# Two transformer layers with a mixture of experts: sorting of rows, loading of weights, norms and causal cut rearranged

### What is the reference?

```python
# attention of layer 1 (layer 0: the same with a window of 64 keys)
scores = jnp.where(causal, q @ k.T * D ** -0.5, -jnp.inf)
out = softmax(scores) @ v
# experts of layer 0: weights normalised by rows, the two best experts of each token
W1 = w1_v / maximum(sqrt(sum(w1_v ** 2, -1)), 1e-12) * w1_g      # H = 1024
W2 = w2_v / maximum(sqrt(sum(w2_v ** 2, -1)), 1e-12) * w2_g
for i in range(8):
    mask = any(top_idx == i)
    h = silu((z * mask) @ W1[i].T + b1[i])
    out += mask * (h @ W2[i].T + b2[i])
x = x + gate * out
# experts of layer 1: H = 512, gelu, no norms; the two outputs are weighted
x = x + gate * (z + w_a * expert_a(z) + w_b * expert_b(z))
```

### What was edited?

- **`moe_weights` is gone.** The weights come in jobs of 512 KB (32 in layer 0, 16 in layer 1) through a ring of 5 buffers: SP loads one, ACT makes the high half, DVE the low half. Five loads, four high and four low halves stand in `moe_route`, three jobs at the start of `moe_tiles`, and the rest between the groups of the first tiles, 4 jobs in a tile in layer 0 and 2 in layer 1. PE waits before each of the first 8 tiles until its expert's jobs are done; every expert now has at least one tile, so tile j never needs an expert after j. The ring lies in the buffer of `x` in layer 0, and in a buffer of its own in layer 1, where `x` stays on the chip.
- **Rows are gathered and scattered by the tiles.** `moe_input` stores the rows in token order (`z_d`). For each tile POOL issues two indirect gathers from `z_d` and two indirect scatters of the outputs to `y_d`, which has a row for each token and choice, and rows for padding. The loops over tiles are written out.
- **The route inverts the slot map** in four chunks of 16 columns of tokens: DVE forms two one-hot matrices (128 x 16 x 78 and 128 x 16 x 128), POOL and ACT each multiply the first by an index, and PE sums 16 products in PSUM. Nine small DVE operations turn that into the lists `src` and `dst`.
- **`moe_combine` reads plain rows**: 8 pieces of 2 x 512 KB by SP, and DVE operations of 1024 columns; in layer 1 ACT does the first weighting and issues the stores. In layer 0 five of the eight pieces of `x` are fetched at the end of `moe_tiles`.
- **Layer 0's norms are summed in the first attention**: in each of the 16 steps SP loads 1 MB of weights after the maxima are sent; POOL squares and adds (six operations of 1024 columns an expert, one of 512 and one of 256); DVE transposes and reduces in two turns in every second step. `moe_input` loads two scale vectors more, among them `w2_g` as 2048 elements of 4 bytes, forms the last sums by 20 small matmuls, and ACT and DVE make the scales ahead of the first rows.
- **The causal mask of layer 1's exponentials** is applied after them: POOL's `affine_select` sets to zero, for the 4 heads, those entries of the diagonal 128 x 128 piece of `a_probs` whose query lies before the key, once for each diagonal block, and the product with V waits for that. The 512 mask matmuls (L707) and the zero-filling DMAs are gone.

The diff, cut to the core:

```diff
+    def weight_load(self, sp, layer, q):
+        ring, src, _ = self.weight_job(layer, q)
+        if q >= RING:
+            sp.wait_ge(self.w_lo, q - RING + 1)
+        sp.dma_start(ring, src).then_inc(self.ring_in[q % RING], 16)
...
+    def weight_hi(self, act, layer, q):
+        ring, _, halves = self.weight_job(layer, q)
+        act.wait_ge(self.ring_in[q % RING], 16 * (q // RING) + 16)
+        self.nc.scalar.activation(halves[0], ring, ACT.Copy).then_inc(self.w_hi, 1)
...
+    def weight_lo(self, dve, layer, q):
+        ring, _, halves = self.weight_job(layer, q)
+        dve.wait_ge(self.w_hi, q + 1)
+        self.nc.vector.tensor_tensor(halves[1], ring, halves[0], ALU.subtract).then_inc(self.w_lo, 1)
...
+            def load_weights(sp, e, second, s):
+                sp.wait_ge(sq_done, 2 * s)
+                for i in range(2):
+                    if second:
+                        src = self.dram["L0_w2T"][bass.ds(e, 1), 512 * i:512 * i + 512, :].rearrange("a (m p) n -> p (a m) n", p=P)
+                        sp.dma_start(wst[:, i, :].rearrange("p (m n) -> p m n", n=D), src).then_inc(wst_in[i], 16)
+                    else:
+                        src = self.dram["L0_w1T"][bass.ds(e, 1), P * i:P * i + P, :].rearrange("a p n -> p (a n)")
+                        sp.dma_start(wst[:, i, :], src).then_inc(wst_in[i], 16)
...
+            def dve_turn(dve, e, half):
+                dve.wait_ge(sum1_ready, e + 1)
+                if 2 * e + half >= 2:
+                    dve.wait_ge(sum1_taken, 2 * e + half - 1)
+                nc.vector.transpose(wtr[:, half, :], wsq[:, 0, 512 * half:512 * half + 512]).then_inc(turned1, 1)
+                dve.wait_ge(turned1, 2 * e + half + 1)
+                src = wtr[:, half, :].rearrange("p (j r) -> p j r", r=32)
+                nc.vector.tensor_reduce(self.sums1[:, e, 16 * half:16 * half + 16], src, AX.X, ALU.add).then_inc(sum1_taken, 1)
...
+                    if NORM and s % 2 and kind == "st" and a in (3, 6):
+                        dve_turn(dve, s // 2, a // 6)
...
-                    for j in range(XT * ROWS // (A * P)):
-                        pool.wait_ge(pv_done, NV * (j + 1))
-                        dst = self.xs_d[layer][j * A * P:(j + 1) * A * P, :].rearrange("(a p) n -> p a n", p=P)
-                        pool.dma_start(dst, zero[:, :].unsqueeze(1).broadcast_to([P, A, 2 * D])).then_inc(self.zero_out, 16)
-                    pool.wait_ge(self.zero_out, 16 * (XT * ROWS // (A * P)) * (layer + 1))
...
+                            mult(wsq[:, 0, :], wst[:, 0, :], wst[:, 0, :]).then_inc(sq_done, 1)
...
+                            add(wsq[:, 0, :], wsq[:, 0, :], wsq[:, 1, :]).then_inc(sum1_ready, 1)
...
+                            add(self.s2[:, e, :], wsq[:, 1, 0:256], wsq[:, 1, 256:512]).then_inc(fold_ch, 1)
...
+                    for j in range(STEPS if layer else 0):
+                        for n, v in enumerate(diagonal):
+                            c, kb, q0, q1 = blocks[v]
+                            pool.wait_ge(exp_done, NE * j + last_u[v] + 1)
+                            tri = probs[:, (j * NV + v) % 2, :, q0:q0 + P]
+                            nc.gpsimd.affine_select(tri, tri, [[0, HG], [1, P]], ALU.is_ge, nothing, 0, -1).then_inc(cut_done, 1)
...
-                    if masked and layer:
-                        mm = nc.tensor.matmul(out[:, 0:P], self.ident_bf[:, :], mask[:, 1, :], start=False, stop=True, skip_group_check=True)
...
+                if v in diagonal:
+                    pe.wait_ge(cut_done, len(diagonal) * s + diagonal.index(v) + 1)
+                else:
+                    pe.wait_ge(exp_done, NE * s + last_u[v] + 1)
...
+                            sp.dma_start(g2[:, :, :], d["L0_ffn_w2_g"].rearrange("e (c p) -> p e c", p=P)).then_inc(small_in, 16)
...
+                        for e in range(EXPERTS):
+                            for c in range(DC):
+                                o = EXPERTS * self.NH + e * DC + c
+                                mm = nc.tensor.matmul(pnr[:, o:o + 1], self.s2[:, e, c * P:(c + 1) * P], ones[:, 0:1], start=True, stop=True, skip_group_check=True)
+                        mm.then_inc(sums_done, 1)
...
+                        sp.dma_start(self.z_d.rearrange("(p t) n -> p t n", t=TILES)[:, tb, :], self.zh[:, tb, :, :].rearrange("p t w d -> p t (w d)")).then_inc(self.z_out, 16)
...
+                        pool.wait_ge(a_hot, c + 1)
+                        nc.gpsimd.tensor_tensor(marks[c % 2][:, :, W:2 * W], hot_a[c % 2], iota[:, CH * c:CH * c + CH].unsqueeze(2).broadcast_to([P, CH, W]), ALU.mult).then_inc(by_tile, 1)
...
+                        nc.scalar.activation(marks[c % 2][:, :, 0:W], hot_a[c % 2], ACT.Copy, scale=pcol).then_inc(by_lane, 1)
...
+                        for n in range(CH):
+                            mm = nc.tensor.matmul(pinv[:, 0:2 * W], hot_b[c % 2][:, n, :], marks[c % 2][:, n, :], start=(c == 0 and n == 0), stop=(c == NCH - 1 and n == CH - 1))
...
+                        hot(hot_a[c % 2], fa[:, part], W).then_inc(a_hot, 1)
+                        hot(hot_b[c % 2], fb[:, part], P).then_inc(b_hot, 1)
...
+                    def gather(j):
+                        if j >= 2:
+                            pool.wait_ge(tr_done, j - 1)
+                        for a in range(2):
+                            col = 2 * j + a
+                            pool.indirect_dma_start(xr[:, j % 2, a, :], None, self.z_d[:, :],
+                                                    bass.IndirectOffsetOnAxis(ap=self.src[:, col:col + 1], axis=0)).then_inc(self.x_got[j % 2], 16)
+                    def scatter(j):
+                        for a in range(2):
+                            pool.wait_ge(y_taken, 2 * j + a + 1)
+                            col = 2 * j + a
+                            pool.indirect_dma_start(self.y_d[:, :], bass.IndirectOffsetOnAxis(ap=self.dst[:, col:col + 1], axis=0),
...
+                    for j in range(4):
+                        gather(j)
+                    for j in range(XT):
+                        if j + 4 < XT:
+                            gather(j + 4)
+                        scatter(j)
...
+                        if j < EXPERTS:
+                            pe.wait_ge(self.w_lo, JPE * j + JPE // 2)
...
+                            for job in at_job.get((j, m), ()):
+                                self.weight_hi(act, layer, job)
...
+                            for job in at_job.get((j, 2 * g + 1), ()):
+                                self.weight_lo(dve, layer, job)
...
+                            sp.dma_start(got[:, n % NG, k, :, :], rows[:, k, n * HT:n * HT + HT, :]).then_inc(got_in[n % NG], 16)
...
+                            nc.scalar.activation(g0, g0, ACT.Copy, scale=self.wt[:, 0, HT * n + t:HT * n + t + 1]).then_inc(weighed, 1)
...
+                            nc.vector.tensor_tensor(g0, g0, g1, ALU.add).then_inc(summed, 1)
...
+                                nc.vector.scalar_tensor_tensor(out=g0[:, t, :], in0=g1[:, t, :], scalar=self.wt[:, 1, HT * n + t:HT * n + t + 1], in1=g0[:, t, :],
+                                                               op0=ALU.mult, op1=ALU.add).then_inc(summed, 1)
...
+                        nc.vector.tensor_tensor(g0, g0, gate[:, n // 2:n // 2 + 1, :].broadcast_to([P, HT, D]), ALU.mult).then_inc(gated, 1)
...
+                        nc.vector.tensor_tensor(xh, xh, g0, ALU.add).then_inc(done, 1)
```

More of the change, by code:

```diff
@@ L652, in attend @@
             NE = len(expu)
+            diagonal = [v for v, (c, j, q0, q1) in enumerate(blocks) if layer and c * HALF + q0 == j * P]
+            cut_done = sem("cut_done")
             first_u = [0] + [u + 1 for u in last_u[:-1]]
@@ L700, in pe_st @@
                 m0 = g0 - j * P
-                masked = m0 < 2 * P if not layer else m0 == 0
+                masked = not layer and m0 < 2 * P
                 for n, h in enumerate(hs):
```

707 lines of the change are left out of this document (368 added, 339 removed).

### What does the profiler show before the change?

How to read it: one execution, slowest core, us unless ns; L and a number is a source line. 1 busy time by engine, 2 the same in 40 slices (tenths; PEclk the granted TensorE clock), 3 DMA queues, 4 the chain that set the end, 5 groups by cost and what they waited for, 6 DMA issues and landing times. The chain is left out here.

```text
span 2707.2 us, 50832 instructions
## 1 busy us (share of the span) xinstructions
PE 2017.4 (75%) x16380; PEld 1435.3 (53%) x16381; DVE 1646.1 (61%) x3394; ACT 1144.5 (42%) x2248; POOL 565.0 (21%) x466
## 2 busy tenths in 40 slices
PE   5994999865879999990295899999998240199940
PEld 2773777654669999980153344444445240177740
DVE  3763666375456656664496777777763784155555
ACT  2761444443544444430164255665565342133310
POOL 1552000013820000006377000000000235400036
PEclk8996999975669999995598699999998555599975
DMA  4348888121631111115246644444400114322254
GB/s 146 117 158 147 174 167 171 36 79 62 237 126 47 46 50 46 49 37 161 71 171 171 95 87 87 87 87 87 87 13 15 43 47 167 116 84 81 81 159 136
DMA packets 215919, 272.84 MB, mean 101 GB/s; under 512 B 26180, under 2 KB 163172, under 8 KB 215268
## 3 DMA queue, kind: packets, MB, share of 16 engines
q1 hardware_dynamic: 197796, 216.96, 31.3%
q0 software_dynamic: 17696, 54.02, 5.8%
q10 hardware_dynamic: 288, 0.05, 0.0%
HBM read 157.93 MB, written 112.23 MB: 100 GB/s over the span
## 5 line engine op out<-in xcount | busy, mean ns | idle before, releaser
L820 DVE TENSOR_REDUCE a_mx<-a_pmx 128x1 f32<-128x512 f32 (+5 forms) x928 | 511.2, 590 | 222.2 <-PE a_pmx L687 100.1
L872 ACT ACTIVATE a_probs<-a_pst 128x512 f32<-128x512 f32 (+2 forms) x864 | 427.1, 552 | 363.9 <-PE a_pst L707 160.4
L682 PE MATMUL a_pmx<-a_Ks,a_Qs 96*128 96x192 bf16 (+4 forms) x1280 | 342.2, 308 | 64.8 <-DMA a_V<-v_d 63.5
L1742 PE MATMUL m_ph<-m_zh,m_w 128*128 128x256 f16 x2808 | 322.3, 274 | 18.2 <-DVE m_zh L1820 18.0
L705 PE MATMUL a_pst<-a_Qs,a_Ks 99*128 99x192 bf16 (+5 forms) x1344 | 318.3, 290 | 10.2 <-ACT a_probs L872 5.0
L1756 PE MATMUL m_py<-m_w,m_zh 128*128 x2808 | 319.4, 273 | 0.1
L1742 PEld LDWEIGHTS m_ph<-m_zh,m_w 128*128 x2808 | 272.6, 98 | 59.6 <-issue 25.8
L1879 POOL DMA_INDIRECT m_got<-m_ys_d,m_slot x128 | 126.8, 990 | 772.8 <-issue 769.8
L1756 PEld LDWEIGHTS m_py<-m_w,m_zh 128*128 128x128 f16 x2808 | 268.5, 98 | 35.4 <-issue 1.5
L682 PEld LDWEIGHTS a_pmx<-a_Ks,a_Qs 96*128 96x128 bf16 x1280 | 123.0, 100 | 245.2 <-DVE a_mx L820 127.5
L718 PE MATMUL a_pacc<-a_probs,a_V 128*32 128x128 f32 (+5 forms) x2688 | 235.6, 422 | 0.7 <-ACT a_probs L872 0.4
(11 more groups left out here) (213 smaller groups left out, 3356.7 us busy)
## 6 DMA issues: line engine op xcount, KB each, us to landing
parts_d<-p_part SPq DMA_DIRECT2D x64, 384.0 KB, 3.2
a_Qs<-parts_d SPq DMA_DIRECT2D x192, 128.0 KB, 5.2
a_Ks<-parts_d SPq DMA_DIRECT2D x192, 128.0 KB, 6.9
xs_d<-a_zero POOLq DMA_DIRECT2D x26, 768.0 KB, 6.1
m_zh<-xs_d SPq DMA_DIRECT2D x78, 256.0 KB, 2.7
m_ys_d<-x_res SPq DMA_DIRECT2D x78, 256.0 KB, 2.2
v_d<-p_vt SPq DMA_DIRECT2D x16, 1024.0 KB, 4.4
a_V<-v_d SPq DMA_DIRECT2D x32, 512.0 KB, 8.6
```

What stands on the lines that cost most here:

```text
L682: mm = nc.tensor.matmul(pmx[:, buf, o:o + cols], Qs[par][0:KROWS, h, i * P:(i + 1) * P], Ks[par][0:KROWS, h, k0:k1], start=True, stop=not ...
L820: nc.vector.tensor_reduce(mx[:, part, hs[0]:hs[0] + len(hs), i], src, AX.X, ALU.max).then_inc(m_done, 1)
L872: nc.scalar.activation(probs[:, (hg * NV + v) % 2, hs[0]:hs[0] + len(hs), q0:q1], src, ACT.Exp, scale=HD ** -0.5).then_inc(exp_done, 1)
L1742: mm = nc.tensor.matmul(ph[:, (G * par + g) % 4, q * ROWS:(q + 1) * ROWS], self.w1[:, bass.ds(e, 1), c, wp, m * P:(m + 1) * P].rearrange(" ...
```

### How fast was the old version?

| | before |
|---|---|
| median of 3 runs (lowest to highest) | 2705.21 us (2701.0 to 2707.33) |
| profiled execution, its own time | 2709.13 us |
| its span | 2707.2 us |
| busy: PE, DVE, ACT, POOL | 75%, 61%, 42%, 21% of the span |
| mean granted clock of TensorE | 0.849 |
| DMA | 272.84 MB, 101 GB/s over the span |

### Did it help?

Faster: a run takes 7.6% less time than it did.

| | before | after |
|---|---|---|
| median (lowest to highest) | 2704.62 us (2701.0 to 2707.33) | 2500.27 us (2496.8 to 2502.63) |
| ratio, 95% interval | | 0.9244 (0.9228 to 0.9260) |
| profiled execution, its span | 2707.2 us | 2494.9 us |
| busy: PE, DVE, ACT, POOL | 75, 61, 42, 21% | 77, 67, 44, 33% |
| mean granted clock of TensorE | 0.849 | 0.870 |

What follows compares the result with a forecast made beforehand. Four stages, together 404 us, were taken to go at the pace of POOL's indirect-DMA queue, with PE bounding tiles and attentions. The terms summed to -248 us: 2461 profiled, 2457 at the median; range 2385 to 2535.

Steps and rivals of the forecast that it cites:

- steps 1 and 2: Both weight stages go, -212 us; combines of 39 and 48 us, -55 in layer 0 and -49 in layer 1.
- Step 3, routes: Routes of both layers: four chunks of work on DVE and POOL add 31 us each, +62 (+22 to +40 each).
- Step 4: Layer 0's norms: +13 us in the input stage (+6 to +18), +12 in the first attention (-5 to +35).
- Step 5, tiles of layer 0: Layer 0's tiles: DVE 11.6 us in the first seven, 0.6 over PE, plus first gathers: +8 us (-3 to +25).
- streams are not hidden: Rival, both layers' tiles: layer 0's first seven take 16 us, layer 1 runs at 7.3 a tile: 2519 us, chance 0.12.
- Step 5, tiles of layer 1: Layer 1's tiles: 6.5 us a tile instead of 6.8, -10 us (-28 to +10).
- Step 6: Second attention: mask matmuls leave PE, POOL's selections of 0.95 us take their place: -17 us (-28 to +10).
- the attentions pay: Rival: the first attention gets 35 us longer and the second 10: 2507 us, chance 0.12.
- The slower rivals: Tiles' indirect DMAs starved, 2791 us, chance 0.03; second attention's selection long at 5.1 us, 2947 us, chance 0.02.

Runs made afterwards that it cites:

- the run with the marks on DVE: The changed kernel with the route's multiplication by the tile's number moved from GpSimd to VectorE: 2493.1 us, ratio 0.9221 to the kernel before.

### Why was the prediction right, and where it was not?

**What bounds the kernel, steps 1 and 2: right.** The argument that four stages went at the pace of POOL's queue held: -219 and -104 us against -212 and -104. DVE is the combines' bound now, at the 1.22 us that the two-input rows gave.

**Step 3, routes: right** within 3 us, and the cause given, that DVE and POOL hold each other up, is what the run with the marks on DVE showed.

**Step 4: the input right in its sum, the first attention undersized.** The input took 9.9 us more, inside its bounds, but its parts missed both ways, so that the sum was partly luck: DVE's first step waits 10.39 us for the gate rows, 1.5 more than the 8.90 of the earlier trace rows and not about 6, and the small matmuls take 7.4 us (601.0 to 608.4) and not 3.7. The first rows start 19.4 us into the stage (609.89), against 9.3 before (579.60):

```profile
601.37 6.99 PE L1399 MATMUL m_pnr<-m_gones,s 128*128 128x1 f32 x32
```

In the attention the turns' work was sized right, but "they wait for POOL's sums" was named and not priced: 20.6 us of DVE's wait. The sums could have been placed: SP's loads follow the send of the maxima, in the earlier trace rows 9 us after the step's first load, then comes the landing (6.4 us for these loads on the page after) and three operations of POOL of about 2 us, so they end beyond the step of 19 us, and the first turn stands early in the next one. With that the place of the turns was the cost and not their work.

**Step 5, tiles of layer 0: the mechanism half seen.** That DVE's low halves hold up the first tiles was right in kind. What failed is the step from a busy sum to a pace, 0.6 us in each of seven tiles or some 4 us in all: DVE's queue is in order, PE's next product needs a copy that stands behind all of the tile's low halves, and the streams lost 15 us. From 736 to 826 us 10.8 of them are waits that the profile puts down to L1216, 6.8 in one piece ahead of the third tile. Nor did any run show seven tiles at 11.6 us: with the copy moved PE lost one wait of 4.5 us and then kept its full pace. The rival "streams are not hidden" gave 31 us for it; the truth lies between, and half of the loss came from the copy's place, with no wait for the ring. Of the edges the first gathers were in the sum, at about the 3.9 us that they cost; the 4.5 us at the stage's end had no term.

**Step 5, tiles of layer 1: wrong.** "The stage takes 6.8 us a tile now; I take 6.5" divided a stage with its edges by 39. The pace of steady tiles was 6.4 us already, by the count of matmuls, and is 6.44 after. So there was nothing to win, while gathers and scatters lengthen the edges by 10 us and the streams cost 8.6. This term alone is 31 of the 44 us. The rival "streams are not hidden" had 7.3 us a tile here, near the 7.2 of the whole stage, but the streams are less than half of the 20.9 us.

**Step 6: right**, -21.7 in the two traces and 13 to 17 by the edit that undoes it, against -17, with the selection cheaper than I took it.

**A near number that would have been luck.** The rival "the attentions pay" stood at 2507, 7 us from the result, but the second attention got 21.7 us shorter where it had 10 longer, and the first cost 19.8 of its 35. In the spans the forecast missed by 36 us and its tile terms by 47; the other terms together came out 11 us better and hid the difference.

**The slower rivals did not come.** The gathers and scatters stay near 1 us beside DVE's work, by the page's groups after (count, busy us, mean ns):

```profile
L1794 POOL DMA_INDIRECT m_zh<-z_d,m_src x156 | 171.2, 1098 | 225.5 <-PE m_pt L1824 182.9
...
L1801 POOL DMA_INDIRECT y_d<-x_res,m_dst x78 | 77.1, 988 | 134.6 <-DVE x_res L1907 133.1
```

The Trainium skill's rule that GpSimd's descriptors starve beside VectorE ("SBUF — State Buffer", the same section) is not seen in these means; the longest gather took 2.02 us, the median 0.99, and whether it was starved no run shows. For the selection the estimate of 5.1 us from its page "GPSIMD Engine Reference" (section "3.1 Elementwise — side-by-side cycle accounting") is eight times the measured 0.634 us; the measurement decides, and the rule does not describe this selection.

### What carries over to other kernels?

Before a pace per tile is worked out, count instructions in a steady window; a stage divided by its tiles hides the edges, and a change from plain to indirect DMAs pays at the edges. Work that is spread over an in-order queue can cost as much by its place as by its size: ask for each inserted block what stands behind it and who waits for that, and move it behind the last thing that another engine needs. A helper engine that shares the operands of the engine it helps may give nothing: here one engine alone was faster than the two.

### What did the runs show of the hardware?

- GpSimd's selection of 128x512 float32 entries in place took 0.633 to 0.636 us in all 128 cases, half of its two-operand product of the same size (1.276 us).
- A VectorE form of 1248 columns took 1.45 us alone and, on the mean of four, 3.0 us in the route with GpSimd's multiplications, three of them about 3.53; GpSimd's multiplication took 4.18 to 4.26 us beside VectorE's forms; alone it was not timed.
- One indirect DMA of 128 rows held GpSimd for 0.95 to 1.1 us on the mean, with 0.3 us to the next, with four or six of them a tile and VectorE at work beside them.
- After 6.8 us without a product TensorE's granted clock was 0.52 in a stretch of ten us (755.9 to 765.9), and the 48 products after the wait took 8.18 us, against some 5 by the pace at clock 1.00.
